# Credits inside each stage's block, constants made earlier, a delta rule's prologue reordered, and the last batch's sums shared in turns

### What is the reference?

```python
def _L0_xattn_ref(q, k, v, mask, Wq, bq, ...):       # q: 32x64x128, k = v: 32x1601x128
    ...
    attn = softmax(where(valid, qh @ kh.T * scale, -inf))      # 16 heads of 8
    return (attn @ vh) @ Wo.T + bo

def _L0_attn_ref(out, W_write, W_read, W_alpha, W_beta, A_log, dt_bias):
    rk = x / maximum(norm(x), 1e-12)
    wk = pad(rk[:, :-1], one zero token in front)
    v = x @ W_write.T
    beta = sigmoid(x @ W_beta.T)
    log_decay = -exp(A_log) * softplus(x @ W_alpha.T + dt_bias)
    ...                                              # chunked delta rule on rk, wk, v
    return out + o @ W_read.T

x = x + _L0_xattn_ref(layernorm(x), ctx, ctx, mask, ...)
x = x + _L0_attn_ref(layernorm(x), ...)
x = x + _L0_ffn_ref(layernorm(x), ...)
x = x + _L1_xattn_ref(ctx, layernorm(x), ...)
x = x + _L1_attn_ref(layernorm(x), ...)
x = x + _L1_ffn_ref(layernorm(x), ...)
```

### Which lines change?

Four things change. (1) The small block with the credits is gone: GpSimd adds the credits and then clears the semaphores of the stage before at the head of its program in the stage's own block. (2) The triangular constants are made by GpSimd in the first cross attention ahead of its first batch. (3) In the last batch GpSimd adds tiles 1, 3, 5, 7 and 9 and TensorE sums 2, 4, 6, 8, 10, 11 and 12. (4) In the first delta rule's prologue the squared length of a key is worked out from the variance of the layer norm, ahead of the normalised tokens, in place of squares and a sum; the gates' products and the values come before the turned keys on TensorE; ScalarE copies the values and writes the shifted keys straight from PSUM.

```diff
     def run(self, sems, body):
-        self.stage, self.credited = [], []
-        s = sems(self)
-        credited = self.credited
-        with self.nc.Block() as block:
-            @block.gpsimd
-            def _(pool):
-                for c in credited:
-                    pool.sem_inc(c, CREDIT)
-        body(self, s)
-        self.nc.clear_and_free_semaphores(self.stage)
+        self.done, self.stage, self.credited = self.stage, [], []
+        body(self, sems(self))
+
+    def begin(self, pool):
+        for c in self.credited:
+            pool.sem_inc(c, CREDIT)
+        if self.done:
+            self.nc.clear_and_free_semaphores(self.done)
...
     def summed(b):
-        return LAST_PTILE if isinstance(b, int) and b == B - 1 else PTILE
+        return (1, 3, 5, 7, 9) if isinstance(b, int) and b == B - 1 else tuple(range(1, PTILE))
...
         @block.gpsimd
         def _(pool):
+            k.begin(pool)
...
             for c in range(4):
                 third(1, c)
+            core_consts(k, pool, s["cmade"])
             step(0, 0, True)
...
             divide(B - 1)
-            core_consts(k, pool, s["cmade"])
...
-                if j >= summed(b):
+                if j > 0 and j not in summed(b):
                     for g in range(4):
                         mm = pe.matmul(PV[32 * g:32 * g + 32, 1, :], k.ones[0:m, 0:32],
...
     # first delta rule, VectorE
-            norm_vector(k, v, s["n"])
+            def squares():
+                var = k.mv[:, :, 1]
+                v.tensor_scalar(t1[:, :], var, LN_EPS, None, ALU.add).then_inc(s["sq"], 1)
+                v.wait_ge(s["sq"], 1)
+                v.reciprocal(t1[:, :], t1[:, :]).then_inc(s["sq"], 1)
+                v.wait_ge(s["sq"], 2)
+                v.scalar_tensor_tensor(out=t2[:, :], in0=var, scalar=float(D), in1=t1[:, :], op0=ALU.mult, op1=ALU.mult).then_inc(s["sq"], 1)
+                v.wait_ge(s["sq"], 3)
+                v.tensor_scalar(ss[:, :], t2[:, :], 1e-24, None, ALU.max).then_inc(s["ss"], 1)
+
+            norm_vector(k, v, s["n"], meanwhile=squares)
             v.wait_ge(s["n"]["norm"], NT)
-            v.tensor_tensor(sq[:, :, :], k.hn[:, :, :], k.hn[:, :, :], ALU.mult).then_inc(s["sq"], 1)
-            v.wait_ge(s["sq"], 1)
-            v.tensor_reduce(ss[:, :], sq[:, :, :], AXX, ALU.add).then_inc(s["ss"], 1)
...
-            v.memset(WR[:, 0, :], 0.0).then_inc(s["mz"], 1)
-            for c in range(NT // 2):
-                v.wait_ge(s["v"], c + 1)
-                v.tensor_copy(V[:, 2 * c:2 * c + 2, :], (PP[:, 0], PP[:, 1])[c % 2][:, 0:2, :]).then_inc(s["vc"], 1)
-                v.tensor_copy(gb[:, :, 2 * c:2 * c + 2], ...).then_inc(s["vc"], 1)
+            v.wait_ge(s["ga"], 1)
+            v.tensor_copy(gb[:, :, :], Gp[:, 0, 0:2 * NT].rearrange("p (n w) -> p w n", w=2)).then_inc(s["vg"], 1)
...
-            v.wait_ge(s["rtc"], NG)
-            v.tensor_copy(WR[:, 0, :].rearrange("p (b t) -> p b t", t=T)[:, :, 1:T],
-                          WR[:, 1, :].rearrange("p (b t) -> p b t", t=T)[:, :, 0:T - 1]).then_inc(s["wk"], 1)
...
     # first delta rule, ScalarE
+            for c in range(NG):
+                act.wait_ge(s["v"], c + 1)
+                act.activation(V[:, 4 * c:4 * c + 4, :], PP[:, c % 2], ACT.Copy).then_inc(s["vc"], 1)
+            act.wait_ge(s["mz"], 1)
+            for c in range(NG):
+                act.wait_ge(s["rt"], c + 1)
+                src = flat(turned[c]).rearrange("p (b t) -> p b t", t=T)
+                act.activation(by_batch(WR, 1)[:, 8 * c:8 * c + 8, :], src, ACT.Copy).then_inc(s["wk"], 1)
+                act.activation(by_batch(WR, 0)[:, 8 * c:8 * c + 8, 1:T], src[:, :, 0:T - 1], ACT.Copy).then_inc(s["wk"], 1)
...
     # first delta rule, TensorE: products of the gates (one batch of 16), values, then turned keys
+            for n in range(NT):
+                mm = pe.matmul(Gp[:, 0, 2 * n:2 * n + 2], k.hT[:, P * n:P * n + P], Wab[:, :], start=True, stop=True)
+            mm.then_inc(s["ga"], 1)
...
             pe.wait_ge(s["rk"], 1)
             for c in range(NG):
                 for j in range(4):
-                    mm = pe.transpose((T1, Wp)[c % 2][:, j, :], rk[:, 4 * c + j, :], k.ident[:, :])
+                    mm = pe.transpose(turned[c][:, j, :], rk[:, 4 * c + j, :], k.ident[:, :])
                 mm.then_inc(s["rt"], 1)
```

More of the change, by code:

```diff
@@ L51, in __init__ @@
         self.nc, self.ctx, self.dram = nc, ctx, dram
-        self.credited = []
+        self.stage, self.credited = [], []
     def sb(self, name, shape, dt=F32, ctx=None):
@@ L189, in norm_sems, with norm_vector @@
     return {n: k.sem(f"{tag}_{n}") for n in ("stats", "mean", "rstd", "plain", "norm", "turned", "copied")}
-def norm_vector(k, v, s, src=None, dst=None, twice=False):
+def norm_vector(k, v, s, src=None, dst=None, twice=False, meanwhile=None):
     src, dst = src or k.x, dst or k.hn
@@ L205, in norm_vector @@
         v.tensor_scalar(k.rstd[:, :], k.mv[:, :, 1], LN_EPS, None, ALU.add).then_inc(s["mean"], 1)
+    if meanwhile is not None:
+        meanwhile()
     v.wait_ge(s["rstd"], 1)
@@ L281, in stage_xattn0 @@
     NU = 26
-    PTILE, LAST_PTILE = 10, 6
+    PTILE = 10
     mx = sb("mx", [P, NP, 5])
@@ L332, in added @@
             b, past = b - 1, past + NK
-        return (PTILE - 1) * b + max(past, 1) if past < summed(b) else None
+        past = max(past, 1)
+        return (PTILE - 1) * b + summed(b).index(past) + 1 if past in summed(b) else None
     with nc.Block() as block:
@@ L423, in third, with add @@
                 pool.tensor_tensor(KP[2][:, c0:c0 + n], RK[:, c0:c0 + n], KP[1][:, c0:c0 + n], ALU.subtract).then_inc(s["k3"], 1)
-            def add(b, a, j):
+            def add(b, a, j, i):
                 wait(pool, s["exp"], NK * b + j + 1)
-                if j == 1:
+                if i == 0:
                     wait(pool, s["sum"], b)
@@ L431, in add @@
                 else:
-                    wait(pool, s["acc"], (PTILE - 1) * b + j - 1)
+                    wait(pool, s["acc"], (PTILE - 1) * b + i)
                     first = acc
@@ L441, in step @@
             def step(b, a, n2):
-                for j in range(1, summed(b)):
-                    add(b, a, j)
+                for i, j in enumerate(summed(b)):
+                    add(b, a, j, i)
                     if 2 <= j < 6 and n2:
                         third(b + 2, j - 2)
-                    if j == (8 if summed(b) == PTILE else 4) and not (isinstance(b, int) and b == 0):
+                    if i == (7 if n2 or len(summed(b)) == PTILE - 1 else 2) and not (isinstance(b, int) and b == 0):
                         divide(b - 1)
@@ L797, in total @@
             def total(b):
-                wait(pe, s["acc"], (PTILE - 1) * b + summed(b) - 1)
+                wait(pe, s["acc"], (PTILE - 1) * b + len(summed(b)))
                 for g in range(4):
@@ L1084, in delta0_sems @@
 def delta0_sems(k):
-    s = {n: k.sem("a1_" + n) for n in ("ldw", "wt", "wc", "sq", "ss", "rn", "rk", "rt", "rtc", "wk", "v", "vc", "g1", "g2", "sp",
+    s = {n: k.sem("a1_" + n) for n in ("ldw", "wt", "wc", "sq", "ss", "ga", "vg", "rn", "rk", "rt", "rtc", "wk", "v", "vc", "g1", "g2", "sp",
                                        "g3", "g4", "mz")}
@@ L1103, in stage_delta0 @@
     dtb = sb("dtb", [P, 1])
-    sq = sb("sq", [P, NT, D])
     ss = sb("ss", [P, NT])
@@ L1120, in stage_delta0 @@
     flat = lambda t: t[:, :, :].rearrange("p a b -> p (a b)")
-    Gp, Qp, T1, Wp = core.PP[0][:, 0], core.PP[0][:, 1], core.T1[0], core.W[0]
+    Gp, Qp = core.PP[0][:, 0], core.PP[0][:, 1]
+    turned = (core.T1[0], core.W[0], core.T1[1], core.W[1])
+    by_batch = lambda t, w: t[:, w, :].rearrange("p (b t) -> p b t", t=T)
     PP, Sm = core.PP[1], flat(core.W[1])
@@ L1135, in _ @@
         def _(pool):
+            k.begin(pool)
+            pool.memset(by_batch(WR, 0)[:, :, 0:1], 0.0).then_inc(s["mz"], 1)
             norm_pool(k, pool, s["n"])
-            pool.wait_ge(s["ss"], 2)
+            pool.wait_ge(s["ss"], 1)
             pool.tensor_tensor(ss[:, :], ss[:, :], k.half[:, 0:NT], ALU.pow).then_inc(s["rn"], 1)
@@ L1146, in _ @@
             norm_scalar(k, act, s["n"], [flat(Gp), flat(Qp)])
-            for c in range(NG):
-                act.wait_ge(s["rt"], c + 1)
-                act.activation(WR[:, 1, 512 * c:512 * c + 512], flat((T1, Wp)[c % 2]), ACT.Copy).then_inc(s["rtc"], 1)
             act.wait_ge(s["g1"], 1)
@@ L1156, in _ @@
             act.activation(alog[:, :], alog[:, :], ACT.Exp).then_inc(s["g3"], 1)
-            act.wait_ge(s["wk"], 1)
-            act.wait_ge(s["vc"], NT)
+            for c in range(NG):
[7 more added lines that the diff above has]
+                act.activation(by_batch(WR, 0)[:, 8 * c:8 * c + 8, 1:T], src[:, :, 0:T - 1], ACT.Copy).then_inc(s["wk"], 1)
+            act.wait_ge(s["wk"], 2 * NG)
+            act.wait_ge(s["vc"], NG)
             with act.Fori(0, NG // 2) as i:
@@ L1174, in _ @@
```

(42 more changed lines are left out.)

### Where does the old version spend its time?

The page is one execution under the profiler, slowest core; times in us unless marked ns, Lnnn a source line. Parts: engine busy times, 40 slices in busy tenths (PEclk is TensorE's granted clock), DMA queues, the critical chain, the costliest instruction groups (busy, mean ns, idle before and its releaser), DMA issues. The chain is left out here.

```text
span 3375.3 us, 61908 instructions
## 1 busy us (share of the span) xinstructions
PE 3005.3 (89%) x19853; PEld 1784.8 (53%) x19900; DVE 2104.5 (62%) x4588; ACT 1509.4 (45%) x2403; POOL 1964.8 (58%) x1259
## 2 busy tenths in 40 slices
PE   4799999999999488997899999999999678888788
PEld 2355555555554386774344444444444357777356
DVE  4577777777777553115776767777775356666552
ACT  2466666666665122335344444444444231112533
POOL 2478877877878220003788888888888424433500
PEclk8799999999999698998999999999999888888789
DMA  6755555555552001001000000000000000000300
GB/s 167 176 182 179 189 189 174 189 196 170 187 184 90 2 0 51 0 0 55 20 20 29 19 29 22 27 29 19 29 19 10 8 1 0 0 0 1 78 1 12
DMA packets 147586, 232.47 MB, mean 69 GB/s; under 512 B 16547, under 2 KB 85227, under 8 KB 147500
## 3 DMA queue, kind: packets, MB, share of 16 engines
q1 hardware_dynamic: 147500, 231.36, 21.4%
HBM read 147.80 MB, written 83.52 MB: 69 GB/s over the span
## 5 line engine op out<-in xcount | busy, mean ns | idle before, releaser
L434 POOL TENSOR_TENSOR sb_a_acc<-sb_a_acc,sb_a_PT 128x1024 f32<-128x1024 f32 x252 | 596.6, 2367 | 35.6 <-ACT sb_a_PT L512 28.9
L595 DVE TENSOR_REDUCE sb_a_mx<-ps_a_A 128x1 f32<-128x512 f32 x768 | 506.2, 686 | 96.6 <-PE ps_a_A L755 91.5
L512 ACT ACTIVATE sb_a_PT<-ps_a_SC 128x1024 f32<-128x1024 f32 (+1 forms) x416 | 425.8, 1023 | 311.7 <-PE ps_a_SC L778 280.0
L1664 POOL TENSOR_TENSOR sb_a_acc<-sb_a_acc,sb_a_PT 128x512 f32<-128x512 f32 (+2 forms) x384 | 487.6, 1270 | 37.3 <-ACT sb_a_PT L1760 10.9
L1760 ACT ACTIVATE sb_a_PT<-ps_a_SC 128x1024 f32<-128x1024 f32 (+2 forms) x256 | 234.3, 916 | 562.4 <-PE ps_a_SC L2039 328.9
L2058 PE MATMUL ps_a_PV<-sb_a_PT,sb_a_XN 128*128 128x512 f32 (+2 forms) x896 | 434.5, 601 | 2.2 <-ACT sb_a_PT L1760 0.7
L1853 DVE TENSOR_REDUCE sb_a_mx<-ps_a_A 128x1 f32<-128x512 f32 x384 | 256.6, 679 | 280.3 <-PE ps_a_A L2014 239.9
L2039 PE MATMUL ps_a_SC<-sb_a_QX,sb_a_XT 128*128 128x512 f32 (+1 forms) x832 | 396.7, 596 | 0.1
L755 PE MATMUL ps_a_A<-sb_a_KS,sb_a_QS 97*128 97x512 bf16 x768 | 301.2, 393 | 21.8 <-DVE sb_a_QS L587 16.1
L789 PE MATMUL ps_a_PV<-sb_a_PT,sb_a_V 128*32 128x256 f32 (+1 forms) x3328 | 267.3, 393 | 3.7 <-ACT sb_a_PT L512 3.3
L778 PE MATMUL ps_a_SC<-sb_a_QS,sb_a_KS 105*128 105x128 bf16 (+1 forms) x3328 | 257.9, 220 | 13.4 <-DVE sb_a_QS L609 13.4
(11 more groups left out here) (528 smaller groups left out, 5913.8 us busy)
## 6 DMA issues: line engine op xcount, KB each, us to landing
sb_a_C<-in_ctx_dram SPq DMA_DIRECT2D x64, 768.0 KB
a_KD<-sb_a_K SPq DMA_DIRECT2D x192, 256.0 KB
sb_a_KS<-a_KD SPq DMA_DIRECT2D x256, 192.0 KB
a_KD<-sb_a_K SPq DMA_DIRECT2D x192, 144.2 KB, 2.6
sb_a_KS<-a_KD SPq DMA_DIRECT2D x256, 108.2 KB
sb_a_QP<-a_QD SPq DMA_DIRECT2D x6, 384.0 KB, 16.5
sb_a_dn<-n_L_ffn_expert_down_dram SPq DMA_DIRECT2D x1, 2048.0 KB
a_QD<-sb_a_PT SPq DMA_DIRECT2D x3, 512.0 KB, 3.5
```

Of the source, the lines that this page charges most:

```text
L434: pool.tensor_tensor(acc[:, :], first[:, :], PT[slot(a, j)][:, :], ALU.add).then_inc(s["acc"], 1)
L512: act.activation(PT[slot(a, j)][0:n, :], SC[(a + j) % 2][0:n, :], ACT.Exp).then_inc(s["exp"], 1)
L595: v.tensor_reduce(mx[:, p, c:c + 1], A[u % 2][:, :], AXX, ALU.max).then_inc(s["am"], 1)
L1664: pool.tensor_tensor(acc[a][0:m, :], first, PT[u % 4][0:m, HQ * i:HQ * i + HQ], ALU.add).then_inc(s["acc"], 1)
```

### What were the times without the change?

| what | value |
|---|---|
| median of 3 runs | 3386.26 us (3374.15 to 3391.3) |
| the profiled execution's own time | 3377.11 us |
| its span in the profile | 3375.3 us |
| PE busy | 3005.3 us (89%) |
| VectorE (DVE) busy | 2104.5 us (62%) |
| ScalarE (ACT) busy | 1509.4 us (45%) |
| GpSimd (POOL) busy | 1964.8 us (58%) |
| L434, GpSimd's sums of exponentials, 252 of 284 instructions | 596.6 us, 2367 ns each |
| L512, the exponentials, 416 instructions | 425.8 us, 1023 ns each |

### What happened to the run time?

Run time went down by 1.3%.

The kernel with the change takes 3342.03 us (median of 4 runs, 3337.32 to 3346.17) against 3387.81 us of the kernel before (4 runs, 3374.15 to 3391.3) on the same chip: a ratio of 0.9874, with a 95% interval of 0.985 to 0.9897. The profiled executions lie closer together: spans of 3340.9 and 3375.3 us, 34.4 us apart.

The account below looks back on a forecast made before the run. Engines waiting for one another at stage seams and in the first cross attention's last batch were taken as the cost; 6.6 (constants), 8 (seams), 5 (last batch) and 11 (prologue) sum to 31 us: 3355 us, 8 in 10 between 3340 and 3370.

Parts of the forecast that it names:

- Constants: End of first cross attention: VectorE is done at 1115.84 us, GpSimd makes constants until 1122.44; moving them gains all 6.6 us.
- Seams: Six seams between stages: one of two barriers goes, gaining about 1.3 us at each, 8 us.
- the half: At each seam, of VectorE's 2.85 us wait behind a small block, only about 1.3 us was counted as gained.
- the strongest rival of the forecast: Layer norms: credits and clearing delay GpSimd's power some 6 us every stage; with slower early batches about 3400 us; slower: 0.03.
- Last batch: Last batch of first cross attention: ScalarE's waits of 3.29 and 1.48 us for GpSimd's sums go, 5 us.
- Prologue: First delta rule's prologue: earlier scaled keys, a copy gone, values and gates ahead; ends near 1154 instead of 1165, 11 us.
- its first reason: Same prologue: the second power no longer waits for squares and sums, so scaled keys come about 8 us earlier.

### Why was the prediction right, and where its steps were off?

The forecast was 3355 us, between 3340 and 3370, from a sum of 31 us; measured were 3342.03 us, 45.8 us below the kernel before in the timed runs and 34.4 us in the profiled executions. The main cause is that waiting at the ends and beginnings of stages was taken away: the idle time of VectorE ahead of the layer norms that stood behind the credits fell from 21.7 to 2.0 us, the last batch of the first attention became 6.1 us shorter, and the first delta rule's loop starts 10.6 us sooner in its stage, there also because VectorE has less to do (9.7 us over the whole kernel). All this lies on the path because stages follow one another with a barrier between them: every stage ends with its slowest engine.

**Constants, 6.6 us forecast: right.** GpSimd was still making constants when VectorE had ended its work. From GpSimd's last division in the stage to the first operation of the next, it took 14.91 us with only the constants put back at the end of the first attention and 7.98 with the whole change: 6.9 us. With the credits in their old block the same stretch took 18.10 us before and 11.33 with the constants moved: 6.8 us. The constants' place and the seam behind them therefore add up.

**Seams, 8 us forecast: too small.** The step that failed is the half: of the wait behind each small block the prediction let one half stay, because credits and clearing would stand in front of GpSimd's own work. With the seams changed alone, the six seams gave 16.0 us, of which 12.8 us were left in the span, and the time fell to 0.9953 of before (0.9939 to 0.9968). VectorE's wait at a seam without the constants fell from 1.4 to 3.4 us to 0.3 to 0.5: nearly the whole, not half. VectorE hands over the sums of its 16 tiles 4.3 us behind the start, and GpSimd has nothing to do for the layer norm before that: in the first delta rule its power, which makes the norm's scales from those sums, still waited 1.47 us for VectorE with the credits and the clearing already done, and in the five stages after the first attention it starts 4.5 to 4.6 us behind VectorE's first operation, before and after alike. Only in the first attention, where GpSimd has four fills of 0.95 us to make, did they stand in the way: the lead of 3.39 us shrank to 1.74 at the power. In this pair of executions the rest went when TensorE waited for a transfer of the context, to 130.90 us against 131.02 before; elsewhere that wait ended as early as 128.26 us. So the strongest rival of the forecast, GpSimd's power held up by 6 us in every stage, came true in one stage, with 1.7 us. Whether the second barrier, the credits or the clearing made the old wait, no run separated.

**Last batch, 5 us forecast: right in mechanism and size.** The prediction took away ScalarE's waits for GpSimd's sums. With the old sums put back into the changed kernel ScalarE waits again 3.59 and 1.56 us for them, and the batch takes 5.05 us more. ScalarE writes into a buffer that GpSimd still has to add; in turns, GpSimd has two tiles' time for each sum. The stage's end moved by 2.7 us only in that one execution, because earlier batches and the projection behind the batch happened to be quicker; that is no property of the old sums, since the same projection took 5.46 to 6.75 us with old sums and 5.54 to 6.49 with new ones. One of GpSimd's sums is slow in either order, 4.21 us with the old sums and 4.00 with the new ones against 2.36, while VectorE adds the bias to the tokens. The Trainium skill's page "GPSIMD Engine Reference" (section 1, Specifications) says that GpSimd shares its SBUF interfaces with VectorE and contends with VectorE's instructions that have two SBUF inputs; the bias addition has two, and the 4.00 us agree.

**Prologue, 11 us forecast: right in size, by luck, since its first reason does not hold.** The loop starts 10.57 us sooner behind its stage's first operation (28.37 against 38.94 us). The prediction named the keys first, scaled 8 us earlier by way of the variance, then the copy that goes away and the new order. The keys did come 7.8 us earlier, but they no longer set the loop's start. Four kernels, one execution each, separate the variance from the rest:

| loop's start behind the stage's first operation | squares and sum | variance |
|---|---|---|
| old order and copies (keys first on TensorE) | 38.94 us | 31.27 us |
| new order and copies (gates, values, then keys) | 30.34 us | 28.37 us |

The variance is worth 7.7 us where TensorE takes the keys first, and 2.0 us where it takes them last; the new order with ScalarE's copies is worth 8.6 us without the variance. Each of the two shortens much the same stretch, so they do not add up: in the new order the keys are ready at 1123.73 us and taken up at 1133.10. What the prediction missed is that a chain which it shortened would no longer be the one that ends last. In its place stands TensorE, which works from 1122.57 to 1135.01 us without a pause on gates, values and keys, and ScalarE's copies behind it. Its granted clock, as a share of 2.4 GHz, was 0.68 and 0.67 over gates and values; with only the constants put back, the same gates' products took 6.96 us at 0.50 in place of 5.25, and the loop started 1.6 us later (29.97 us). So the 2.0 us, from single executions, are the least certain number of the table.

**The difference between 34.4 and 45.8 us is not a part of the change that was overlooked.** The forecast was counted from 3386.26 us, the median of three runs of the kernel before. In 13 later runs, in another session, that kernel took 3370.46 to 3389.30 us with a median of 3376.78, and 3342.03 us lie 34.7 us below that, as the spans say. The change was also split into two kernels, the seams alone and all but the seams, timed beside these 13 runs: their ratios 0.9953 and 0.9931 multiply to 0.9884, their spans fell by 12.8 and 24.2 us, 37.0 in sum (a ratio of 0.9890); both lie inside the interval of the whole (0.985 to 0.9897). The spread of the kernel before goes with TensorE's clock: over the 13 runs the mean granted clock falls from 0.946 in the fastest to 0.940 in the two slowest, 0.6% for 0.6% of time.

Where single executions lose it was seen in part. The second attention's loop has turns of 32.89 and 33.31 us by turns; in some executions one or two turns take 34.5. It happened in no turn of the profiled execution before and in two with the change, which makes its second attention 0.32 us longer although its seam gained 2.96. The stretches of two such turns, first before, then with the change (length, busy time and, in brackets, instructions of TensorE's matmuls, its weight loads, VectorE, ScalarE and GpSimd; granted clock, DMA share, GB/s):

```profile
1800.00:1806.00 6.00, 6.00 (x18) 2.68 (x18) 6.00 (x15) 4.52 (x9) 3.11 (x4) 1.00 0.00 0
```

```profile
1769.00:1777.00 8.00, 8.00 (x18) 3.54 (x18) 6.34 (x15) 4.78 (x9) 3.42 (x4) 0.79 0.00 0
```

Eighteen matmuls lie in 6 us of one and in 8 us of the other, where the mean granted clock is 0.79, so that a part of them ran at 1.2 GHz and the rest at 2.4 GHz, and the turn is 1.62 us longer; in both kernels TensorE had waited 1.43 us for VectorE's maxima shortly before. The opening of the same stage differs too: 12 to 16 us behind the stage's first operation the granted clock was 0.50 in the kernel before and in the one with the change, and 0.95 with the old sums put back, whose loop came to its first maxima 3.4 us sooner. The Trainium skill's page "TensorE: Matmul & The Clock Gate" (section Part 1: The HAM clock gate) says that the number of slow matmuls at a kernel's start varies from run to run; this opening, where TensorE begins after 11 us of idle time, agrees in kind; the turns inside the busy loop are not the start of which that sentence speaks. Which stretches ran slow in the timed runs without a profile stays open.

### What carries over to other kernels?

Where stages follow one another with barriers, read at each seam which engine ends last and which is needed last in the next stage: bookkeeping of semaphores cost nearly nothing on an engine whose first result is wanted 4 us later and that has little else to do until then, and 1.4 to 3.4 us in a block of its own. Before a chain is shortened, look for what the engine behind it does until then, since here the order of the work on that engine decided whether the gain was 7.7 us or 2.0. For parts of a few microseconds in 3.3 ms, compare stretches between marks in the traces, since one turn at a lower clock hides them in the total. And begin such a stretch at an event that the edit leaves alone: the idle time ahead of an operation also moves with the end of that engine's own work.

### What did the runs show of the hardware?

The same 32 matmuls of a projection, each time behind 3.27 or 3.28 us of waiting, took 5.46 to 5.54 us in three executions (granted clock 0.81 to 0.83 in the 9 or 10 us around) and 6.30 to 6.75 in five (0.65 to 0.66); kernels with the old and with the new sums stand in both groups. This difference made the constants look worth 7.74 us of wait with the new seams and 6.56 with the old ones, where the stretch from the last division shows 6.9 and 6.8.

A GpSimd sum of 128x1024 that met VectorE's bias addition took 4.00 us in place of 2.36, and the bias addition, which had begun while the sum before was still running, took 4.02 us, where other VectorE operations of two inputs and the same 128x2048 took 2.29.
